# Four graph layers on one core: the eight spline weights of an edge kept in PSUM

## What was changed

`hat8`, 32 float32 values in each partition, is no longer a part of the SBUF tensor `arena` but the first 32 columns of `psB`, the second half of the PSUM tensor `psAB`, which the spline pass doesn't use. The instructions that write and read it are the same. The layout of all other tensors stays.

```diff
         hat2 = R[:, o:o + 4 * J].rearrange("p (j a b) -> p j a b", a=2, b=2)
-        hat8 = R[:, o + 4 * J:o + 12 * J].rearrange("p (j a b) -> p j a b", a=2, b=4)
         o += 12 * J
...
         psE = pb("psE", 1024)
         row_sums = psAB[:, :].rearrange("p (w c) -> p w c", w=SV)
+        hat8 = psB[:, 0:KS * J].rearrange("p (j a b) -> p j a b", a=2, b=4)
         ps_turned, ps_product = (psA, psB), (psCD, psE)
```

## What the kernel has to compute

```python
w = jnp.where(bits_f[None] > 0, frac[:, None, :], 1.0 - frac[:, None, :])
weights = jnp.prod(w, axis=-1)                                   # [E, 8]
...
xj = x[src]
z = (B[:, :, None] * xj[:, None, :]).reshape(Etot, S * x.shape[1])
msg = z @ W.reshape(S * x.shape[1], W.shape[2])
agg = jax.ops.segment_sum(msg, dst, num_segments=x.shape[0])
...
x = x + _L0_gnn_ref(h, edge_attr_3, ...)     # spline layer
x = x + _L1_gnn_ref(h, edge_index, ...)      # attention layer
x = x + _L2_gnn_ref(h, edge_index, ...)      # three graph convolutions
x = x + _L3_gnn_ref(h, edge_index, 12500, ...)  # mean of neighbours
```

## Where the time went without the edit

| | before |
|---|---|
| median of 3 runs | 11167.33 us (11131.15 to 11167.91) |
| the profiled execution: time, span | 11191.25 us, 11189.4 us |
| TensorE matmul busy | 7611.8 us (68%) |
| VectorE busy | 4282.8 us (38%) |
| ScalarE busy | 4151.8 us (37%) |
| GpSimd busy | 7308.7 us (65%) |
| granted TensorE clock, mean | 0.809 |
| line 1187 (z), 392 times | 899.6 us, 2295 ns each |

### Profiler output for the unedited kernel

The page is one execution under the profiler, slowest core; times in us unless marked ns, Lnnn a source line. Parts: engine busy times, 40 slices in busy tenths (PEclk is TensorE's granted clock), DMA queues, the critical chain, the costliest instruction groups (busy, mean ns, idle before and its releaser), DMA issues. The chain is left out here.

```text
span 11189.4 us, 187303 instructions
## 1 busy us (share of the span) xinstructions
PE 7611.8 (68%) x43252; PEld 6448.1 (58%) x43253; DVE 4282.8 (38%) x10967; ACT 4151.8 (37%) x6139; POOL 7308.7 (65%) x6163
## 2 busy tenths in 40 slices
PE   4887777778788366667677777756665665663666
PEld 4887777778788354555555555544554454442445
DVE  6664444444454623333333333442232222224223
ACT  0110000000011133333333333427765774774776
POOL 3778888888887577777777776654535553553553
PEclk9998888888898667777777778868877886886888
DMA  7911111111111233333232222228867885885886
GB/s 263 406 29 15 14 14 14 14 14 14 14 14 12 36 63 62 61 62 60 59 60 58 59 58 56 56 66 237 250 203 200 242 258 154 242 248 152 246 237 189
DMA packets 926246, 1261.57 MB, mean 113 GB/s; under 512 B 326349, under 2 KB 615420, under 8 KB 926075
## 3 DMA queue, kind: packets, MB, share of 16 engines
q1 hardware_dynamic: 403691, 987.27, 27.1%
q0 software_dynamic: 519824, 272.26, 16.0%
q10 hardware_dynamic: 2560, 0.53, 0.0%
HBM read 1052.87 MB, written 206.66 MB: 113 GB/s over the span
## 5 line engine op out<-in xcount | busy, mean ns | idle before, releaser
L561 POOL DMA_INDIRECT gath<-sum_tab,idx_block x1792 | 1790.3, 999 | 1871.6 <-DVEq L1095 1022.0
L837 PE MATMUL psAB<-one_hot,arena 128*128 128x128 f32 x15680 | 2345.3, 312 | 661.1 <-DVE one_hot L1158 614.6
L837 PEld LDWEIGHTS psAB<-one_hot,arena 128*128 128x128 f32 x15680 | 2206.5, 218 | 709.1 <-issue 700.9
L561 POOL DMA_INDIRECT gath<-spline_tab,idx_block x1568 | 2034.4, 1297 | 595.8 <-issue 533.6
L535 POOL DMA_INDIRECT dense<-count_block,cell_block x1120 | 1894.9, 1692 | 498.9 <-issue 346.1
L945 PE MATMUL psCD<-arena_r 128*128 128x512 f32 x5096 | 1623.2, 472 | 818.7 <-ACT arena_r L746 494.3
L561 POOL DMA_INDIRECT gath<-gat_tab,idx_block x1568 | 1537.8, 981 | 717.4 <-issue 496.4
L945 PEld LDWEIGHTS psCD<-arena_r 128*128 128x128 f32 x5096 | 1116.8, 230 | 1199.1 <-issue 968.1
L746 ACT ACTIVATE arena_r<-stage 128x1792 fp32r<-128x1792 f16 x728 | 1198.2, 1688 | 802.3 <-PE psCD L945 351.4
L1391 DVE SCALAR_TENSOR_TENSOR one_hot<-iota_row,tile_base,dstf 128x512 fp32r<-128x512 f32 x632 | 476.0, 753 | 2368.5 <-PE psAB L931 1559.5
L677 ACT ACTIVATE edge_count<-psE x490 | 83.9, 171 | 3164.4 <-PE psCD L845 2457.6
(11 more groups left out here) (248 smaller groups left out, 9481.5 us busy)
## 6 DMA issues: line engine op xcount, KB each, us to landing
stage<-dense SPq DMA_DIRECT2D x728, 448.0 KB
hT<-dense SPq DMA_DIRECT2D x728, 448.0 KB
dense<-stage SPq DMA_DIRECT2D x182, 896.0 KB
arena<-dst_rows SPq DMA_DIRECT2D x392, 256.0 KB
gath<-sum_tab,idx_block POOLq DMA_INDIRECT x1792
gath<-spline_tab,idx_block POOLq DMA_INDIRECT x1568
gath<-gat_tab,idx_block POOLq DMA_INDIRECT x1568
sum_tab<-arena_r SPq DMA_DIRECT2D x28, 896.0 KB, 4.7
```

Of the source, the lines that this page charges most:

```text
L561: nc.gpsimd.indirect_dma_start(out=dest[:, s, j, :], out_offset=None, in_=table, in_offset=bass.IndirectOffsetOnAxis(ap=idx_block[:, c:c + ...
L837: nc.tensor.matmul(block, z[:, w, j, k * P:(k + 1) * P], oh32[:, j, :], start=(j == 0), stop=(j == J - 1))
```

## Expected

GpSimd was taken to bound the first message pass, with TensorE's bound close behind; of a 534 us gather ceiling, plus a few tens, 410 us were to arrive, giving 10755 us, between 10640 and 10860.

## Timing with the edit

Slower: a run takes 0.96% more time than it did.

The changed kernel takes 11266.48 us (median of 10 runs, 11209.16 to 11284.69), the kernel before on the same chip 11154.88 us (10 runs, 11125.59 to 11170.59). The ratio is 1.0096, with a 95% interval of 1.0079 to 1.0113: the change costs about 1%, where a gain of 3.7% was forecast.

What follows compares the result with a forecast made beforehand.

Steps and rivals of the forecast that it cites:

- Two SBUF inputs of VectorE hold GpSimd up, and PSUM weights end it: First message pass: gathers beside line 1187's multiplication, which reads two SBUF tensors, are held; mean 1.298 us should become 0.95.
- a ceiling of 534 us from the gathers: First message pass: 1534 gathers x (1.298 - 0.95) us, with a few tens more from scatters and copies.
- the VectorE operation of the attention pass: Reads PSUM and SBUF inside a gather still taking 0.95 us; taken as evidence that one SBUF input doesn't hold GpSimd.
- The multiplication keeps its 2.29 us: Line 1187 in the first message pass: its time should stay 2.29 us with the weights in PSUM.
- reads of PSUM at half rate: Strongest way to slower: repeated operand, 2.3 us more in each of 392 multiplications, giving 11520 us; slower had chance 0.02.
- GpSimd bounds the pass, so its saved time shortens it until TensorE's bound: Stretch from 1280 us: GpSimd alone needs 489 of 580 us, TensorE about 465; 510 expected, a gain of 70.
- a third of a microsecond of handshake: Added to TensorE's 439 us busy time for each of 74 visits in the 580 us stretch, giving about 465.
- Six stretches: First message pass: six stretches like that from 1280 us, smaller gains where groups have more visits; 410 us arrive.

Runs made afterwards that it cites:

- run 615: Not a run label: 615 counts late completions in the run with PSUM weights, gathers kept, the pass's 440 scatters left out; 11269.50 us (0.9878).

## Review

### Why the prediction was wrong

**The main cause.** With the weights in SBUF, VectorE's multiplication held GpSimd up for part of each group. The change ended that, as forecast. But GpSimd's indirect DMAs keep TensorE's completions back, and without the hold they cost the spline pass more. With neither gathers nor scatters in it, the pass took 2503 us with the weights in PSUM and 2511 us in SBUF; with the gathers and no scatters it took 3326 and 2833 us. In that form the change lengthens the pass by 494 us. With all scatters in place GpSimd was itself the bound before (leaving them out took the pass from 3449 us to 2833 on another chip), and freeing it gives part of the loss back: 3449 us became 3576 us. The loss stands where no scatters are issued: the first 112 groups went from 749 to 856 us, the other 280 from 2685 to 2707 us.

**Two SBUF inputs of VectorE hold GpSimd up, and PSUM weights end it: right, in size too.** Forecast was a ceiling of 534 us from the gathers. One gather fell from 1297 to 962 ns, over 1568 of them 525 us, and GpSimd's busy time in the whole kernel fell by 560 us. One reading behind it was loose: the VectorE operation of the attention pass that was said to lie inside a gather runs from 4009.72 to 4010.41 us and the gather from 4009.29 to 4010.24, so they overlap for 0.52 us of 0.69. The Trainium skill, "GPSIMD Engine Reference", section "Specifications", says that GpSimd shares its SBUF interfaces with VectorE and that VectorE instructions with two SBUF inputs contend with it; the traces agree, a gather beside the multiplication took 2.52 us before and 0.99 after.

**The multiplication keeps its 2.29 us: right.** It took 2287 ns, after 2295. The way to a slower kernel that was named, reads of PSUM at half rate, didn't occur; the kernel got slower another way.

**GpSimd bounds the pass, so its saved time shortens it until TensorE's bound: the step that failed.** That bound was put at 465 us in the 580 us from 1280 us on, as TensorE's busy time of 439 us plus a third of a microsecond of handshake for each of 74 visits, and 510 us were expected for that work; over the pass 410 us were to be gained, and the kernel took 112 us more. No row stood behind that third. After the change the same 580 us held 75 visits, one more, 7.7 us each; TensorE was busy for 464 us of them and idle for 116, 1.5 us a visit. Six stretches were added up with gains of nearly the same size, but the first 112 groups, without scatters, lost 107 us. A matmul's recorded end is modelled, and the delay between that end and the semaphore, which VectorE and ScalarE wait for, was not in the sum. It was in the trace of before too, 0.6 us on average at the product that frees a one-hot matrix (line 840), hidden beside waits for gathers. After, it is 1.9 us, and VectorE's waits that no recorded end explains grew from 125 to 1005 us, more than the 825 us for gathers that went. GpSimd's gain turned into 684 us of waiting for slots. The Trainium skill, "Perfetto Trace Analysis", section "Tensor Engine Instruction (MATMUL, LD_WEIGHTS)", says that the profiler computes a TensorE end from the instruction's size and doesn't observe it; in the pass without gathers and scatters the two agree within 0.02 us, in the changed kernel a semaphore came 7.4 us after its record's end.

**The clock is a companion, not the cause.** From 200 to 2600 us the granted clock is 0.87 before and 0.86 after, and 0.99 in the passes without gathers and scatters (1.0 is the level of 2.4 GHz, 0.5 that of 1.2 GHz). In the changed kernel it was at 1.0 until about 2022 us and at 0.5 from 2024 us, after TensorE's stop that began at 2018 us. So late completions can cost twice, and part of the distance between 2503 and 3326 us is probably the clock (0.89 in the latter); how much wasn't measured.

**What stays open.** The runs show that gathers do it and that they cost less where VectorE's two SBUF inputs hold GpSimd, but not by which path. In the kernel before, about six in ten of the completions that came over 0.3 us late came out during a multiplication, after the change 4%: a hold, which freezes GpSimd within an instruction, seems to let them through while VectorE doesn't need them. No run isolated that, as none has gathers with a hold and the weights in PSUM, or gathers without a hold and the weights in SBUF. A pause of GpSimd by a semaphore in the place of the hold made the kernel slower still (1.0276 of before, 1.0240 to 1.0312), so it doesn't stand in for the hold. That VectorE's reads of PSUM are to blame is unlikely: they cost nothing without gathers (2503 against 2511 us), and with gathers and no scatters 512 of 693 late completions had no part of a multiplication in their delay. In that run 615 of the 693 came out while GpSimd ran no instruction, so it isn't the instruction on the engine alone that holds them; whether it is the packets or something else that follows it wasn't told apart. The page "Trainium Architecture — The Big Picture" of the Trainium skill says, in "What this means for kernel authors", that the engines' side and the DMAs' side of SBUF can't contend and that on the engines' side only VectorE and GpSimd do; the runs show TensorE's completions delayed by gathers, through SBUF or through something else.

### What to carry to other kernels

A bound taken from recorded busy time holds only as long as completions follow the records: where an engine waits on TensorE, compare the end of the matmul's record with the start of the waiter, and take the difference into the bound before a faster neighbour is priced. A faster or freer engine changes what runs at the same time: ask whom its instructions disturb, not only how much it saves. Here half the indirect gathers beside TensorE cost next to nothing (13 to 42 us), and all of them made a pass of 2503 us a third longer (weights in PSUM, no scatters), so in this kernel fewer gathers would be worth far more than undisturbed ones.

### What the runs showed that was not expected

- Indirect gathers of GpSimd stretch a pass in which neither TensorE nor VectorE ever waits for one of them: 2503 us without, 2516 us with 784, 3326 us with 1568 (weights in PSUM, no scatters).
- The delay hits TensorE's semaphores and not those of VectorE and ScalarE: 1.9 us on average at line 840 of the changed kernel, 0.01 us for the others. Completions that were held back come out together, down to 0.05 us apart, where the silent pass has 0.33 us between them.
- Being held went with a shorter pass than being free or waiting: with the same gathers and no scatters it takes 2833 us where VectorE's two SBUF inputs hold GpSimd, 3326 us free, 3540 us with a pause by semaphore between the first and the second gather, and 3654 us with the pause ahead of the first.
